# Second attention: maxima in rows 96 and 97, first score product on 96 rows, constants by fill

**Profiler page.** How to read it: one execution, slowest core, us unless ns; L and a number is a source line. 1 busy time by engine, 2 the same in 40 slices (tenths; PEclk the granted TensorE clock), 3 DMA queues, 4 the chain that set the end, 5 groups by cost and what they waited for, 6 DMA issues and landing times.

```text
span 522.2 us, 12935 instructions
## 1 busy us (share of the span) xinstructions
PE 417.3 (80%) x4658; PEld 324.4 (62%) x4658; DVE 409.7 (78%) x935; ACT 257.7 (49%) x550; POOL 246.7 (47%) x384
## 2 busy tenths in 40 slices
PE   3988886946899999999999935188998983877683
PEld 2877775522899999999998923155665651422341
DVE  1688877467699989998899777188898956899893
ACT  2567666526334554435535431036565666355650
POOL 4355568621476766776675353334554211000054
PEclk9799999777899999999999986579999996999998
DMA  8556662222122223122322158933333200000012
GB/s 251 198 206 212 211 210 92 82 63 65 42 63 62 61 67 109 61 61 64 115 69 55 47 135 148 185 91 95 101 95 101 66 8 0 2 1 0 1 61 100
DMA packets 44231, 47.75 MB, mean 91 GB/s; under 512 B 8380, under 2 KB 39388, under 8 KB 44188
## 3 DMA queue, kind: packets, MB, share of 16 engines
q1 hardware_dynamic: 35692, 33.30, 21.2%
q0 software_dynamic: 6912, 13.41, 10.6%
q10 hardware_dynamic: 1584, 0.51, 0.4%
HBM read 31.29 MB, written 9.32 MB: 78 GB/s over the span
## 4 chain that ended last, share of the span: by engine, by line
PE 44%; DVE 21%; DMA 10%; issue 8%; ACT 6%; POOL 5%; SPq 3%; DVEq 1%; ACTq 1%; POOLq 0%
PE ps L820 18%; PE ps L831 8%; DMA region_w<-region_w 4%; DMA region_r<-in_ctxT 3%; PE ps L930 2%; PE ps L917 2%; DVE region_w L1649 2%; DVE region_w L1499 2%; ACT region_w L1164 2%; PE ps L899 2%; PE ps L889 2%; PE ps L727 2%; DMA xs<-in_x 2%; DVE region_w L1671 2%; DVE region_w L1330 2%
## 5 line engine op out<-in xcount | busy, mean ns | idle before, releaser
L820 PE MATMUL ps<-region_r,region_x 128*128 128x128 f16 x1872 | 112.4, 220 | 3.7 <-DVE region_x L1462 2.0
L820 PEld LDWEIGHTS ps<-region_r,region_x 128*128 128x128 f16 x1872 | 108.9, 99 | 5.5 <-issue 2.8
L594 POOL DMA_INDIRECT planes<-region_r,dest_i x39 | 48.5, 1244 | 41.8 <-DVE region_r L1455 41.8
L1100 ACT ACTIVATE region_r<-ps 128x512 f32<-128x512 f32 x39 | 23.3, 597 | 76.1 <-PE ps L820 76.1
L831 PE MATMUL ps<-region_r 128*128 128x256 f16 x468 | 57.5, 272 | 1.9 <-DVE region_r L1449 1.9
L1553 DVE TENSOR_REDUCE region_w<-ps 128x4 f32<-128x512 f32 x64 | 43.2, 684 | 17.9 <-PE ps L899 17.1
L587 POOL DMA_INDIRECT xg_row<-rows_kept,source_i x39 | 39.7, 1018 | 32.8 <-DVE source_i L1421 16.9
L1164 ACT ACTIVATE region_w<-ps 128x512 f32<-128x512 f32 x64 | 38.0, 600 | 23.1 <-PE ps L917 16.8
L831 PEld LDWEIGHTS ps<-region_r 128*128 128x128 f16 x468 | 44.1, 98 | 6.5 <-DVE region_r L1468 2.1
L1444 DVE SCALAR_TENSOR_TENSOR region_r<-ps,region_r 128x512 f32<-128x512 f32 x39 | 26.9, 690 | 14.2 <-ACT region_r L1100 13.5
L899 PE MATMUL ps<-region_w 128*128 128x128 f16 x256 | 26.2, 230 | 13.8 <-DMA region_w<-region_w 13.5
(11 more groups left out here) (261 smaller groups left out, 974.1 us busy)
## 6 DMA issues: line engine op xcount, KB each, us to landing
region_x<-in_experts SPq DMA_DIRECT2D x10, 768.0 KB, 4.6
region_w<-region_w SPq DMA_DIRECT2D x96, 64.0 KB
stage<-in_experts SPq DMA_DIRECT2D x6, 768.0 KB, 4.4
xs<-in_x SPq DMA_DIRECT2D x4, 512.0 KB
region_r<-in_ctxT SPq DMA_DIRECT2D x16, 128.0 KB
rows_kept<-region_x SPq DMA_DIRECT2D x16, 128.0 KB, 2.4
region_w<-in_keysT SPq DMA_DIRECT2D x16, 128.0 KB, 2.3
out_x<-region_r SPq DMA_DIRECT2D x16, 128.0 KB, 1.7
```

The lines of the kernel that those rows point to most:

```text
L594: pool.indirect_dma_start(out=planes[:, :], in_=y_out[:, n % 2, :], in_offset=None, out_offset=bass.IndirectOffsetOnAxis(ap=dest_i[:, n:n ...
L820: last = mm(bank(1 + 2 * k.p + n // HC)[:, n % HC * P:(n % HC + 1) * P], w[:, c, n * P:(n + 1) * P], xgT[:, k.p, (a + c) * P:(a + c + 1) * P],
```

**Starting point.**

| what | before |
| --- | --- |
| median of 3 runs (lowest to highest) | 523.36 us (523.03 to 526.09) |
| the profiled execution's own time, its span | 523.9 us, 522.2 us |
| busy: PE, PEld, DVE, ACT, POOL | 417.3, 324.4, 409.7, 257.7, 246.7 us |
| first score product, 256 products (L899, PE) | 26.2 us busy, 13.8 us idle before, 13.5 of it for the transfers into the stacks |
| second score product, 256 products (L917, PE) | 25.6 us busy, no idle time before |
| 316 to 339 us: granted TensorE clock, busy share of the DMA engines | 0.57, 0.96 |
| 361 to 385 us: busy PE, DVE, ACT; granted clock, DMA | 21.48, 20.84, 14.97 us; 1.00, 0.38 |

**Computes.**

```python
def _L1_xattn_ref(k, q, v, Wk, Wq, Wv):        # b = 16 tiles, s = 128, 16 heads of 16
    kh, qh, vh = (per head: k @ Wk.T, q @ Wq.T, v @ Wv.T)
    scores = einsum('bqhd,bkhd->bhqk', qh, kh) / sqrt(16)
    out = einsum('bhqk,bkhd->bqhd', softmax(scores), vh)

x = x + _L0_xattn_ref(_layernorm(x), ctx, ctx, ...)     # first attention, one head
x = x + _L0_ffn_ref(_layernorm(x), ...)                 # 8 experts, top 2
x = x + _L1_xattn_ref(ctx, _layernorm(x), ctx, ...)     # second attention: here
x = x + _L1_ffn_ref(_layernorm(x), ...)                 # quantised feed-forward
```

**Patch.** The maxima move from rows 48 and 49 to rows 96 and 97. The first score product runs on rows 0 to 95 alone, so that it does not see them, and the transfer of zeros for each tile goes. The stacks of the keys are filled with 1024 instead of zeros, which puts the constant in rows 48 to 127 without the six transfers of ones; rows 48 to 95 and 98 to 127 of the queries stay zero.

```diff
+    MAXIMA = 96
-        one_rows, zero_rows = take([P], f16), take([P], f16)
-        kst_from, mst_from, qst_from = [16 + 8 * STACKS] * 2, [16] * 2, [16 * T // 2] * 2
+        kst_from, mst_from, qst_from = [16] * 2, [16] * 2, [16 * T // 2] * 2
 # queries_stacked (SP)
-                sp.dma_start(qst[k.t % STACKS][3 * DH:3 * DH + 2, :, :],
-                             zero_rows[0:2 * NH, :]).then_inc(c_qst[k.p], 16)
                 sp.dma_start(stack(qst[k.t % STACKS], 2), qhl[k.p][:, 1, :, :]).then_inc(c_qst[k.p], 16)
 # before the steps (SP)
-            sp.wait_ge(const_ready, 4)
-            for t in range(STACKS):
-                sp.dma_start(kst[t][3 * DH:3 * DH + 2, :, :], one_rows[0:2 * NH, :]).then_inc(c_kst[t % 2], 16)
+            sp.wait_ge(const_ready, 3)
 # GpSimd
-            nc.gpsimd.memset(zero_rows, 0.0)
-            nc.gpsimd.memset(one_rows, SHARE).then_inc(const_ready, 1)
 # c_scores (TensorE)
-                        pe.wait_ge(c_qst[k.p], qst_from[k.p] + (k.half + 1) * 64)
+                        pe.wait_ge(c_qst[k.p], qst_from[k.p] + (k.half + 1) * 48)
-                        last = mm(bank(4 + g % 2)[:, j * P:(j + 1) * P], qst[k.t % STACKS][:, n, :],
-                                  kst[k.t % STACKS][:, n, :], start=True, stop=True)
+                        last = mm(bank(4 + g % 2)[:, j * P:(j + 1) * P], qst[k.t % STACKS][0:MAXIMA, n, :],
+                                  kst[k.t % STACKS][0:MAXIMA, n, :], start=True, stop=True)
 # c_qcopy (ScalarE)
-                    act.wait_ge(c_qst[k.p], qst_from[k.p] + k.half * 64)
+                    act.wait_ge(c_qst[k.p], qst_from[k.p] + k.half * 48)
 # c_maxima_copy (ScalarE)
-                act.dma_start(qst[k.t % STACKS][3 * DH:3 * DH + 2, :, :], mT[k.p][0:2 * NH, :]
+                act.dma_start(qst[k.t % STACKS][MAXIMA:MAXIMA + 2, :, :], mT[k.p][0:2 * NH, :]
 # VectorE, the fill of the stacks
-                last = nc.vector.memset(stacks[:, part, :, :], 0.0)
+                last = nc.vector.memset(stacks[:, part, :, :], SHARE if n < 2 else 0.0)
```

**Effect.** New time over old: 1.0119, so slower.

| what | after |
| --- | --- |
| median of 4 runs (lowest to highest) | 530.71 us (528.98 to 531.19) |
| the kernel before beside it, median of 4 runs | 523.89 us (523.03 to 526.09) |
| ratio, 95% interval | 1.0119 (1.0087 to 1.0151) |
| the profiled execution's own time, its span | 530.5 us, 528.8 us |
| busy: PE, PEld, DVE, ACT, POOL | 421.5, 327.2, 416.4, 256.6, 246.3 us |

What follows compares the result with a forecast made beforehand. The sync queue's issues were taken to bound the second attention; 0.46 us per tile over nine or ten tiles gave 4 to 4.6 us, less VectorE's share, plus at most 0.5 us for ones: 519.4 us, range 515.5 to 526.5.

Steps and rivals of the forecast that it cites:

- The fills stay four of the same size: Fills of the stacks: four of the same size after the change, with no added time counted.
- The gain from the sync queue: Second attention: one 0.66 us issue less per tile, step 5.62 to 5.16 us, 4 to 4.6 us over nine or ten tiles.
- The mechanism: Second attention: sync queue issues eight transfers per tile with hardly a gap; without one, TensorE and exponentials bind at 5.16 us.
- The transfers of ones: Six transfers, 4.1 us of issue, go; next keys waited for GpSimd, DMA engines saturated; no more than 0.5 us counted.
- The way to the slower side that was named: First score product on 96 rows breaks weight-load overlap: 0.8 us per tile, about 528 us; slower by over 1%: 0.15.
- The evidence taken for it: Last stage: a group of six weight loads ending on 64 rows carries 0.21 us of idle time.

**Why the prediction was wrong.**

The forecast was 519.4 us, from 515.5 to 526.5; the kernel took 530.71 us, 1.2% more than before (ratio 1.0119, interval 1.0087 to 1.0151). The main cause is the fill of the key stacks with 1024 instead of zeros: two fills that cost 6.40 us more.

**"The fills stay four of the same size" was the step that failed,** a term that the forecast put at nothing without a reason. They cover the same bytes, not the same number of elements. The fill of zeros ran as 3072 words of 32 bits in 2.62 us, the fill of 1024 as 6144 half-precision numbers in 5.18 us, and the idle time ahead of it went from 0.59 to 1.23 us. Two such fills cost 6.40 us more, all ahead of the first queries of the second attention. The trace of before showed the form: its rows for these fills say 128x3072 uint32 where the program fills half-precision numbers, so the speed hung on the value being zero. The Trainium skill bears on this in "VectorE: DVE Perf Modes", section "Zero memsets can be issued as uint32 (trn2)": a fill takes one cycle per element whatever the type, and zeros over 2-byte elements can be issued as half as many words. The traces agree: 0.84 and 0.85 ns per element in the two forms, and from the start of one fill to that of the next 1.04 ns per element in both.

This is shown, not only argued. With that one line changed alone in the kernel before, it took 530.07 us (ratio 1.0127, interval 1.0058 to 1.0196). With the whole change, but the same bits written as 3072 words of 32 bits, it took 520.27 us (0.9977, interval 0.9945 to 1.0009), and the fills were back at 2.62 us. The kernel before, measured beside these two, took 522.05 us.

**The gain from the sync queue shows in the traces at about half of the size given, and its worth in the measured time is not settled.** The forecast was 4 to 4.6 us from one issue less per tile on the queue that issues the transfers into the stacks, with a step of 5.16 us, not 5.62 us, for nine or ten tiles. From the first score product to the last row statistics the attention took 94.26 us instead of 96.51 us, 2.25 us less. Of all six traces the two with seven issues per tile show 94.24 and 94.26 us there, the four with eight 95.76 to 96.51 us. The measured times don't settle it. With the fast fill (the same bits as 32-bit words) the change took 1.78 us less than the kernel before at the medians, with an interval that holds no gain too (ratio 0.9945 to 1.0009); and the whole change (ratio 1.0119) and the fill alone (1.0127) can't be told apart. Putting the transfer of zeros back into the kernel with the fast fill made the attention 1.92 us longer in the trace, and the measured time 4.19 us; 2.42 of the 4.90 us between these two traces lie ahead of the fills and behind the attention, where the instructions are the same.

The mechanism was right: the waits for the stacks behind the very first score product are 1.6 to 3.8 us in the four traces with eight issues and 0.0 and 0.4 us in the two with seven, and eight tiles in the middle took 5.20 us each. There VectorE had become the bound beside TensorE, as the windows of the kernel after show (stretch, its length, busy time and instructions of PE, PEld, DVE, ACT and POOL, granted clock, DMA share, GB/s):

```profile
346.35:351.35 5.00, 4.40 (x26) 2.88 (x26) 3.87 (x10) 0.74 (x2) 0.00 (x0) 0.50 0.65 122
351.35:356.35 5.00, 4.00 (x26) 2.96 (x25) 4.06 (x11) 1.60 (x4) 2.19 (x4) 0.50 0.29 75
356.35:361.35 5.00, 5.00 (x40) 3.22 (x41) 2.94 (x7) 1.71 (x4) 2.21 (x4) 0.50 0.41 110
361.35:366.35 5.00, 5.00 (x73) 3.62 (x71) 4.07 (x11) 3.44 (x8) 2.39 (x5) 0.89 0.27 69
...
371.17:412.75 41.58, 40.71 (x588) 28.06 (x584) 40.76 (x105) 27.36 (x65) 22.71 (x41) 1.00 0.40 105
```

In the last row VectorE is busy 40.76 of 41.58 us and TensorE 40.71 us. The first rows show why the gain holds for fewer tiles than nine: for 15 us from the first score product, after 8.80 us in which TensorE did nothing, its granted clock is 0.50, the lower level of 1.2 GHz, and from 356 to 366 us TensorE is busy all the time, so that an earlier transfer buys nothing there. The kernel with only the fill changed, which keeps the eight issues, shows the same: 0.50 in its first three windows, and a TensorE that is busy all the time from 355.5 to 365.5 us. The kernel before had 0.57, 0.77 and 0.89 in these three windows, after 9.68 us of idle time; why it rose sooner there is open. Counted by the first key transfer of each tile, the kernel with only the fill changed and the kernel after take 17.64 and 17.96 us from the fifth to the eighth tile, and 33.20 against 31.08 us for the six steps after that: the 2.1 us come from those six.

**The transfers of ones were rightly given little.** The forecast gave them not more than 0.5 us, because the next keys wait for GpSimd. The sync queue's first key transfer now follows the fills at once (324.96 us, the fills end at 324.93), where before 4.12 us of issues lay between; yet the next keys were issued 8.61 us after the fills in both kernels, as soon as GpSimd had made them. The whole stretch from the fills to the first product is 0.89 us shorter (21.42 us), but with the 96 rows alone, and all transfers kept, it was 21.25 us, so that no part of the 0.89 us can be put down to the ones.

**The way to the slower side that was named, weight loads that lose their overlap on 96 rows, is not what happened.** It would have given about 528 us, near the measured time, for another reason. With the 96 rows alone in the kernel before, it took 523.66 us (ratio 1.0026, interval 0.9993 to 1.0059), which excludes a cost of that size but not one of up to 3 us. Its trace shows none: the attention took 95.76 us against 96.51 us before, and the idle time ahead of the weight loads of the two score products that no wait explains is 0.6 and 6.8 us, as in the kernel on 128 rows with only the fill changed. The evidence taken for it was a group that ends on 64 rows, from which nothing follows for 96.

**What stays open** is 1.34 us in the last stage and 2.00 us ahead of the fills between the two traces, where no instruction was changed. In the last stage it goes with the clock at its first products. In windows of 7.5 us that begin 18 us after the start of the attention's last row statistics, before and after,

```profile
453.30:460.80 7.50, 6.48 (x41) 3.06 (x42) 6.49 (x11) 5.15 (x7) 0.00 (x0) 1.00 0.00 1
```

```profile
458.60:466.10 7.50, 6.28 (x34) 3.31 (x36) 5.23 (x9) 4.56 (x6) 0.00 (x0) 0.81 0.00 0
```

the granted clock is 1.00 and 0.81. The kernel with the fast fill had 1.00 there and the other three experiments 0.77. The last stretch is 86.82 and 86.85 us long in the two traces at 1.00 and 88.19 to 88.80 us in the four at 0.77 to 0.81. The two kernels with 96 rows and eight issues measured 0.3% above the kernel before, at the edge of what their intervals settle; in their traces the attention is no longer than before, and the last stretch is, by 1.6 and 1.7 us. Whether the change has a part in that was not tried.

**What to carry to other kernels.**

Read the type and the element count of a fill in the trace before its value is changed: a fill of zeros may run as words twice as wide, and another value then costs twice the time unless it is written as wide words by hand. When a constant is moved from a transfer to a fill, ask which engine's path the fill lies on; six transfers whose going saved nothing that the traces show were traded here for 6.4 us on the critical path. And when a queue is named as the bound, count the gain only over the tiles in which no other engine is already full.

**What the runs showed of the hardware.**

- A VectorE fill went by elements, not bytes: 2.62 us for 3072 words of 32 bits, 5.18 us for 6144 half-precision numbers. A word that is not zero was as fast as zero when written as float32 (2.62 us).
- The idle time shown ahead of a fill grew with its elements as well, 0.59 to 1.23 us, so that each slow fill cost 3.20 us more, and not only the 2.56 us by which it is longer.
- Switching between products on 128 and on 96 rows added no idle time at the weight loads (0.6 and 6.8 us over the attention for the two score products, as with 128 rows alone), while in the last stage 0.21 us stand ahead of the groups of six loads that end on 64 rows.
- The issue of a transfer took about as long for 8 KB (0.65 us) as for 64 KB (0.60 us) on the sync queue, so that a small transfer takes as much of the queue as a large one there.
